# Two-layer transformer on one core: attention slots, broadcasts by transposes, a fused FFN tile end, and down matmuls in bursts

### Which function is being tuned?

```python
# layer 0
x = x + a_alpha * attention(ada_rmsnorm(x, t, attn_gamma_w, attn_beta_w), W_q, W_k, W_v, W_o)
x = x + f_alpha * (swiglu(ada_rmsnorm(x, t, ffn_gamma_w, ffn_beta_w)) @ out_w.T + out_b)
# layer 1
h = x * ((cond @ norm_w.T + 1.0)[:, None, :] * rsqrt(mean(x * x) + 1e-6))
val, gate = split(h @ up_w.T, 2)
h = val * gelu(gate)
scale = 127.0 / clip(max(abs(h), axis=-1), 1e-5)          # one per token
hq = clip(round(h * scale), -128, 127) / scale
y = hq @ weight_quant(down_w).T + x                       # down_w rounded to -1, 0, 1 times its mean
```

### What does the change do?

Four things are changed. (1) In attention the values of a batch stand in one slot instead of two halves, and the projections come in twos over six slots instead of threes over four. (2) A broadcast row is made by four transposes of a column that is repeated along the free dimension; the diagonals and the operations that built them go. (3) At the end of an FFN tile, one fused operation per bank replaces two; the bias times its factor is added to the residual beforehand, by ScalarE in step 10. (4) In the last stage the down matmuls come in four bursts of four blocks, after steps 5, 9 and 13 and after the last; q has eight slots instead of four; the output of tile t - 2 is evacuated in steps 1 to 4 of tile t, one bank per step; the scale rows are made ahead of step 1's values, and the norm begins at step 8 instead of 11, with two steps between sum and broadcast.

```diff
+BURST = 4
+C_NORM = 8
+Q_SLOTS = 2 * BURST
-VALUE_PARTS = ((0, 0), (0, 0), (0, 0), (0, 2), (0, 0), (2, 4), (0, 0), (0, 0))
-PROJECT = (3, 3, 3, 0, 0, 0, 0, 3)
+VALUE_PARTS = ((0, 0), (0, 0), (0, 0), (0, 0), (0, 4), (0, 0), (0, 0), (0, 0))
+PROJECT = (2, 2, 2, 2, 0, 2, 2, 0)
...
+        def replicate(pe, at, v):
+            for c in range(KT):
+                mm = pe.transpose(bank[at][:, 128 * c:128 * c + 128], v[:, c:c + 1].to_broadcast([128, 128]),
+                                  ident[:, :])
+            return mm
...
-            pool.wait_ge(s_nt, 12 * T + 12)
-            pool.tensor_tensor(rdiag[:, :, :], EYE, spread(r), ALU.mult).then_inc(s_rd, 1)
 
         def norm_rows(pe, T, at):
-            pe.wait_ge(s_rd, T + 1)
-            pe.matmul(bank[at][:, :], ones[:, :], rdiag[:, :, :].rearrange("p c q -> p (c q)"),
-                      start=True, stop=True).then_inc(s_nb, 1)
+            pe.wait_ge(s_nt, 12 * T + 12)
+            replicate(pe, at, nrm[:, 2]).then_inc(s_nb, 1)
...
             if after0:
-                at_least(pe, s_y, KT * t)
+                at_least(pe, s_xo, KT * t)
...
+                if j == 10:
+                    act_.wait_ge(s_xr, 16 * (T + 1))
+                    act_.wait_ge(s_modv, 4)
+                    for m in range(KT):
+                        act_.activation(xr[:, m], xr[:, m], ACT.Identity,
+                                        bias=fbias[:, t, m:m + 1]).then_inc(s_xb, 1)
...
             for m in range(KT):
-                at_least(dve, s_xo, KT * t + m)
-                dve.tensor_scalar(ytmp[:, :], bank[Y_BANK[m]][:, :], bo[:, m:m + 1], mod(t, F_A, m),
-                                  ALU.add, ALU.mult).then_inc(s_y, 1)
-                dve.wait_ge(s_y, KT * t + m + 1)
-                dve.tensor_tensor(xr[:, m], xr[:, m], ytmp[:, :], ALU.add).then_inc(s_xo, 1)
+                dve.scalar_tensor_tensor(out=xr[:, m], in0=bank[Y_BANK[m]][:, :], scalar=mod(t, F_A, m),
+                                         in1=xr[:, m], op0=ALU.mult, op1=ALU.add).then_inc(s_xo, 1)
...
+        def down_burst(pe, t, j0):
+            if j0 == 0:
+                pe.wait_ge(s_xo, KT * (B + t))
+            for j in range(j0, j0 + BURST):
+                pe.wait_ge(s_q, JT * t + j + 1)
+                for m in range(KT):
+                    mm = pe.matmul(bank[Y_BANK[m]][:, :], wdq[:, j, 128 * m:128 * m + 128], q[j % Q_SLOTS][:, :],
+                                   start=(j == 0), stop=(j == JT - 1))
+                mm.then_inc(s_D, 1)
...
                 gate_up(pe, s + 1, 1, par)
+            if prev:
+                pe.wait_ge(s_sc, 5 * (t - 1) + 5)
+                replicate(pe, C_BANK, ascale[:, 1]).then_inc(s_bs, 1)
+                replicate(pe, N_BANK, afac).then_inc(s_bf, 1)
+            if cur:
                 value_up(pe, s + 1, 1, par)
...
+            def step(j, p):
                 if cur:
+                    gate_up(pe, s + j, p, par)
+                    value_up(pe, s + j, p, par)
+                if prev and j % BURST == 1:
+                    down_burst(pe, t - 1, j - 1 - BURST)
+            for j in range(2, JT):
                 if norm:
+                    if prev and j == C_NORM:
                         pe.wait_ge(s_fc, t)
+                    norm_pe(pe, T + 1, j - C_NORM + 10, 12)
+                step(j, j % 2)
             if prev:
+                down_burst(pe, t - 1, JT - BURST)
...
+            if prev:
+                scales()
             if cur:
+                product(0, 0)
+                split_up_lo(dve, s + 2, 2, 0, rawC)
...
+            def step(j, p, ahead=True, end=False):
...
+                product(j, p)
                 if prev and ahead:
+                    quantise(j + 1, hid[:, j - 1])
...
+                maximum(j, p)
+                if prev and behind and j < KT + 1:
+                    output(t - 2, j - 1)
```

More of the change, by code:

```diff
@@ L867, in block @@
             return hid01[:, par, j] if isinstance(j, int) and j < 2 else hid[:, j - 2]
-        def down(pe, t, j, slot, first=False, last=False):
-            pe.wait_ge(s_q, JT * t + j + 1)
-            if first:
-                pe.wait_ge(s_y, KT * (B + t))
-            for m in range(KT):
-                mm = pe.matmul(bank[Y_BANK[m]][:, :], wdq[:, j, 128 * m:128 * m + 128], q[:, slot],
-                               start=first, stop=last)
-            mm.then_inc(s_D, 1)
+        def down_burst(pe, t, j0):
[7 more added lines that the diff above has]
+                mm.then_inc(s_D, 1)
         def pe_C(pe, t, par, prev=True, cur=True, norm=True):
@@ L896, in pe_C @@
                 gate_up(pe, s + 1, 1, par)
+            if prev:
[3 more added lines that the diff above has]
+            if cur:
                 value_up(pe, s + 1, 1, par)
-            def step(j, r, first=False):
+            def step(j, p):
                 if cur:
-                    gate_up(pe, s + j, r % 2, par)
-                if prev and first:
-                    pe.wait_ge(s_sc, 6 * (t - 1) + 5)
-                    pe.matmul(bank[C_BANK][:, :], ones[:, :], diag[0][:, :, :].rearrange("p c q -> p (c q)"),
-                              start=True, stop=True).then_inc(s_bs, 1)
-                    pe.wait_ge(s_sc, 6 * (t - 1) + 6)
-                    pe.matmul(bank[N_BANK][:, :], ones[:, :], diag[1][:, :, :].rearrange("p c q -> p (c q)"),
-                              start=True, stop=True).then_inc(s_bf, 1)
-                if cur:
-                    value_up(pe, s + j, r % 2, par)
-                if prev:
-                    down(pe, t - 1, j - 2, (r - 2) % 4, first=first)
-            step(2, 2, first=True)
-            with pe.Fori(0, 2) as i:
-                for r in range(4):
-                    step(4 * i + (3 + r), 3 + r)
-            for j in range(11, JT):
+                    gate_up(pe, s + j, p, par)
[3 more added lines that the diff above has]
+            for j in range(2, JT):
                 if norm:
-                    if prev and j == 11:
+                    if prev and j == C_NORM:
                         pe.wait_ge(s_fc, t)
-                    norm_pe(pe, T + 1, j - 1)
-                step(j, j)
+                    norm_pe(pe, T + 1, j - C_NORM + 10, 12)
+                step(j, j % 2)
             if prev:
-                down(pe, t - 1, JT - 2, 2)
-                down(pe, t - 1, JT - 1, 3, last=True)
+                down_burst(pe, t - 1, JT - BURST)
         def act_C(act_, t, par, prev=True, cur=True, norm=True):
@@ L944, in act_C, with dve_C, product @@
             step(1, 1)
-            if prev:
-                act_.wait_ge(s_bf, t)
-                act_.wait_ge(s_y, KT * (B + t - 1))
-                act_.activation(fac[:, :], bank[N_BANK][:, :], ACT.Copy).then_inc(s_fc, 1)
             for j in range(2, JT):
                 step(j, j % 2, end=(j == JT - 1))
+                if prev and j == KT + 2:
+                    act_.wait_ge(s_bf, t)
+                    act_.wait_ge(s_xo, KT * (B + t - 1))
+                    act_.activation(fac[:, :], bank[N_BANK][:, :], ACT.Copy).then_inc(s_fc, 1)
                 if norm:
-                    norm_act(act_, T + 1, 1 - par, j, t + 1, C_G, ZERO)
-        def dve_C(dve, t, par, prev=True, cur=True, norm=True):
+                    norm_act(act_, T + 1, 1 - par, j - C_NORM + 10, t + 1, C_G, ZERO)
+        def dve_C(dve, t, par, prev=True, cur=True, norm=True, behind=True):
             T, s = 2 * B + t, JT * (B + t)
-            def product(j, p, jp):
+            def product(j, p):
                 dve.wait_ge(s_act, s + j + 1)
                 dve.wait_ge(s_U, s + j + 1)
-                to = block(jp, par) if jp is not None else hid[:, j - 2]
-                if prev and not (isinstance(j, int) and j < 2):
+                if prev and j >= 2:
                     dve.wait_ge(s_q, JT * (t - 1) + j + 1)
-                dve.tensor_tensor(to, bank[U_BANK][:, :], act[:, p], ALU.mult).then_inc(s_mul, 1)
+                dve.tensor_tensor(block(j, par), bank[U_BANK][:, :], act[:, p], ALU.mult).then_inc(s_mul, 1)
             def maximum(j, p, first=False):
@@ L1038, in weights_quantise @@
                 dve.tensor_scalar(wdq[:, j], w, -ROUND, None, ALU.add).then_inc(s_wq, 1)
-            if cur:
-                product(0, 0, 0)
-                split_up_lo(dve, s + 2, 2, 0, rawC)
             if prev:
                 scales()
+            if cur:
+                product(0, 0)
+                split_up_lo(dve, s + 2, 2, 0, rawC)
             if not cur:
+                for m in range(KT):
+                    output(t - 2, m)
                 dve.wait_ge(s_bs, t)
@@ L1050, in dve_C @@
                     if j > 0:
-                        rounded(j - 1, (j - 1) % 4, block(j - 1, 1 - par), j > 4)
-                output()
+                        rounded(j - 1, block(j - 1, 1 - par))
+                for m in range(KT):
+                    output(t - 1, m)
                 return
@@ L1314, in _ @@
```

(2 more changed lines are left out.)

104 lines of the change are left out of this document (48 added, 56 removed).

### What does the profiler show before the change?

The page is one execution under the profiler, slowest core; times in us unless marked ns, Lnnn a source line. Parts: engine busy times, 40 slices in busy tenths (PEclk is TensorE's granted clock), DMA queues, the critical chain, the costliest instruction groups (busy, mean ns, idle before and its releaser), DMA issues.

```text
span 2896.9 us, 42408 instructions
## 1 busy us (share of the span) xinstructions
PE 2820.3 (97%) x14776; PEld 2204.9 (76%) x14826; DVE 1672.6 (58%) x2486; ACT 1377.4 (48%) x2592; POOL 560.5 (19%) x666
## 2 busy tenths in 40 slices
PE   7999999999999999999999999999999999999997
PEld 5777777777776878787888788888777777777774
DVE  4866866866867353535343544445666566566566
ACT  4866866866866343433344343434433433334331
POOL 2211211211211030202112120303213213213100
PEclk9999999999999999999999999999999999999999
DMA  5323323323325110101010100031101011011001
GB/s 169 83 78 106 81 74 97 94 74 89 99 76 177 71 52 0 51 0 51 0 51 0 51 14 36 25 134 51 44 29 44 0 44 43 0 44 44 0 30 44
DMA packets 51756, 163.11 MB, mean 56 GB/s; under 512 B 8608, under 2 KB 8608, under 8 KB 41888
## 3 DMA queue, kind: packets, MB, share of 16 engines
q1 hardware_dynamic: 51616, 161.26, 18.1%
HBM read 85.73 MB, written 25.17 MB: 38 GB/s over the span
## 4 chain that ended last, share of the span: by engine, by line
PE 80%; issue 12%; DVE 4%; POOL 3%; ACT 0%; DMA 0%; POOLq 0%; DVEq 0%; ACTq 0%; SPq 0%
PE bank L715 35%; PE bank L741 12%; PE bank L427 7%; PE bank L349 6%; PE bank L404 5%; PE bank L458 4%; PE bank L364 3%; PE bank L508 3%; PE bank L875 2%; DVE xr L844 1%; POOL ss L244 1%; PE bank L287 1%; DVE ytmp L841 1%; PE bank L250 1%; POOL sq L236 1%
## 5 line engine op out<-in xcount | busy, mean ns | idle before, releaser
L715 PE MATMUL bank<-h,up 128*128 128x512 f32 x6144 | 1477.7, 397 | 25.2 <-DVE hid L964 12.1
L715 PEld LDWEIGHTS bank<-h,up 128*128 128x128 f32 x6144 | 1157.5, 189 | 292.9 <-issue 16.5
L420 ACT ACTIVATE P<-bank,negmax 128x512 f32<-128x512 f32 x512 | 352.6, 690 | 146.6 <-DVE negmax L409 142.1
L409 DVE TENSOR_REDUCE negmax<-bank 128x1 f32<-128x512 f32 x512 | 350.0, 685 | 115.9 <-PE bank L404 111.7
L732 ACT ACTIVATE act<-bank 128x512 f32<-128x512 f32 x256 | 152.3, 595 | 486.4 <-PE bank L715 356.2
L741 PE MATMUL bank<-hidden,dn 128*128 128x512 f32 x1536 | 368.1, 389 | 0.0
L771 DVE TENSOR_TENSOR prod<-bank,act 128x512 f32<-128x512 f32 x128 | 88.5, 691 | 464.4 <-PE bank L715 464.4
L741 PEld LDWEIGHTS bank<-hidden,dn 128*128 128x128 f32 x1536 | 288.5, 188 | 60.6 <-issue 0.4
L427 PE MATMUL bank<-ident,P 128*128 128x128 f32 x2048 | 308.8, 273 | 3.2 <-DVE PT L441 1.7
L274 POOL TENSOR_TENSOR nrm<-nrm 128x4 f32<-128x4 f32 x72 | 29.9, 415 | 1449.3 <-DVE nrm L264 1445.5
L427 PEld LDWEIGHTS bank<-ident,P 128*128 128x128 f32 x2048 | 253.5, 141 | 59.0 <-issue 6.0
(11 more groups left out here) (108 smaller groups left out, 2844.7 us busy)
## 6 DMA issues: line engine op xcount, KB each, us to landing
QK<-stage SPq DMA_DIRECT2D x384, 128.0 KB, 2.3
xn<-x SPq DMA_DIRECT2D x24, 1024.0 KB, 4.9
xr<-x SPq DMA_DIRECT2D x24, 1024.0 KB, 4.8
x<-xr SPq DMA_DIRECT2D x16, 1024.0 KB, 3.9
rawB<-wB SPq DMA_DIRECT2D x16, 768.0 KB, 5.5
rawC<-wC SPq DMA_DIRECT2D x16, 512.0 KB, 3.3
out<-xr SPq DMA_DIRECT2D x7, 1024.0 KB, 3.9
rawD<-wD SPq DMA_DIRECT2D x8, 512.0 KB, 5.7
```

The costliest lines, as they stand in the source:

```text
L409: dve.reduce_max(negmax[:, n:n + 1], bank[S_BANK[n % 3]][:, :], AX.X, negate=True).then_inc(s_nm, 1)
L420: act_.activation(P[:, n % 4], bank[S_BANK[n % 3]][:, :], ACT.Exp, bias=negmax[:, n:n + 1], accum_out=sums[:, n // UN % 2, c:c + 1]).then_ ...
L715: mm = pe.matmul(bank[to][:, :], up[:, p, a, D * half + 128 * kt:D * half + 128 * kt + 128], h[:, par, c, kt], start=(k == 0), stop=(k == 11))
```

### How fast was the old version?

| | |
|---|---|
| median of 3 runs | 2896.01 us (2891.96 to 2896.26) |
| the profiled execution | 2898.66 us, span 2896.9 us |
| mean granted clock of TensorE | 0.993 |
| busy, share of the span | PE 97%, PEld 76%, DVE 58%, ACT 48%, POOL 19% |

### Did it help?

The edit saved 1.6% of the run time.

The changed kernel takes 2848.46 us, median of 4 runs (2848.21 to 2849.76), against 2895.11 us for the kernel before (4 runs, 2891.96 to 2896.26): a ratio of 0.984, 95% interval [0.9824, 0.9859]. The profiled execution took 2848.21, with a span of 2846.4, against 2898.66 of the profiled one before.

A forecast was written before the change was run, and what follows sets the result against it. TensorE was taken to bound all three stages; -17.0 (attention), -22.4 (FFN), -3.0 and -4.3 (last stage), -1.4 (tail) sum to -48.1 us from 2898.7: 2850.6, less 2.7 for the median: 2848, range 2824 to 2872 (own range 2836 to 2860).

The forecast's parts named there:

- Part 1: Attention slots: switches save 17.9 us, the norm-sum's wait 2.9, slot 12's new wait loses 7.2; with broadcasts 3.4, -17.0.
- the exponentials come late: Rival, attention: transposes wait for late exponentials; at 1.0 us in each of 64 groups of eight slots, 2912; chance 0.03.
- Part 2: Broadcasts by transposes: 0.42 us saved per norm, 3.4 in attention; last-stage waits of 2.60 and 0.29 for diagonals go.
- Part 3: FFN tile ends: fused operations remove the border gaps and clock falls, 19.0 us; with eight broadcasts, -22.4.
- Part 4: Last stage: first tile -3.0 us; the seven others -4.3 in sum, after two new stalls of 15.0 and 8.4.
- (a): Last stage, steps 0 to 4: DVE late, its SBUF-only operations meeting GpSimd's squares; 2.5 us in six tiles, 15.0 lost.
- (b): Last stage, earlier norm: steps 11 and 12 hold no burst, TensorE waits 1.4 us at a gate; six tiles, 8.4 lost.
- Tail: End of the kernel: of TensorE's 7.28 us idle, two diagonal builds of 0.69 go, -1.4.
- The last stage keeps its whole gain: Rival, last stage: DVE slips between GpSimd's operations and the later norm stall hides; 23.4 us less, 2825; chance 0.17.
- DVE loses the last stage: Rival, last stage: all eight DVE operations collide with GpSimd, 8.5 us instead of 2.5 in six tiles; 2884; chance 0.20.
- The slot change does nothing: Rival, attention: what is saved in switches is lost in chunks of two and waits; 2865; chance 0.08.
- The clock did not fall at the new transposes: Rival, new transposes: the clock falls at 32 places, 1.72 us each, 55 more, 2903; chance 0.02.

The follow-up runs named there:

- the first experiment: The changed kernel with attention's old slot plan (values in two halves in slots 3 and 5, projections in threes): 2858.54 us, ratio 0.9873.

### Why the prediction came out

*Total.* Forecast 2848, measured 2848.46. That it agrees to half a microsecond is luck, since not every step held. Attention fell short by 6.5, and the start of the program, the last stage and the tail gave more than forecast (1.65, 1.6 + 5.2 and 0.5; with the 0.2 that the FFN lacks, 8.8). The 1.65 of the start was put at nothing without a reason: eight broadcasts each were counted for attention and FFN, and the very first, ahead of them, was not. In all versions of the changed kernel the first weight projection starts at 25.48 to 25.65 instead of 27.75 (26.4 with doubled broadcasts); what of that arrives at the first scores varies, from 56.2 to 57.6 in eleven versions with the same start. Two more errors met at the end: the profiled execution fell by 50.4 instead of 48.1, and the median of the changed kernel lies 0.25 above its profile, where the forecast took off the 2.7 by which the median before lay below its own.

*Part 1, the step that failed.* Three of its terms held: a switch is worth 0.34 (slots 24 to 31 and 40 to 47, which meet no wait, went from 10.55 to 10.21 in sum), twos of projections cost nothing (a slot with two takes 1.13, of which scores and transposes are 0.67 and two matmuls 0.45), and the norm-sum's 0.36 went. The wait at slot 12 was sized at 0.9 and is 0.70 idle, 1.0 by the slot's length. The step that failed is the sum of -17.0: for what the new slots make late it has the term of slot 12 alone. Slots 19 and 35 lose 0.28 and 0.44 in each of the first seven tiles, 0.72 x 7 = 5.0 of the missing 6.5. In the first tile the scores of slot 3 wait 0.89 for the first exponential instead of 0.21, another 0.7; the rest is not assigned. The cause in slots 19 and 35 was named in the rival "the exponentials come late", where the short slots leave less time to ScalarE; that rival looked at one operation in one slot (1.1 to spare in slot 11) and at a uniform lateness. In the trace it is not the exponential but the evacuation, and in the changed kernel only where a norm operation and a staging copy stand ahead of it. That the cause is ScalarE's queue is shown from both sides: with these operations spread the two waits go; with them bunched three new ones come and that of slot 35 grows.

*Part 2.* Held, in size: 0.44 a row in the FFN (132.42 to 131.98), 0.43 by doubling. In attention with the old slots only 0.24 a tile of it showed (110.17 to 109.93), since the wait for ScalarE's copy took back 0.2 in slot 12. The wait of 2.60 in the first tile went.

*Part 3.* The sum held (22.2 against 22.4), its division is only partly shown. The fused operation lasts 0.74 to 0.75 in all 32 places, and the gap of 12.0 is its doing. The 6.8 for falls of the clock were counted as the gap's after-effect, and no fall is left now that no gap is; but the gap put back brought no fall. The gap put back was a little shorter (1.71 to 1.76 against 1.72 to 1.86 behind the first tile's). Whether the old falls hung on that stays open.

*Part 4.* The mechanism held in both stalls, sizes were off in both directions. (a) was put at 2.5 in six tiles and is 1.9 by the start times (0.46 + 1.15 idle) in five: the last tile has no next norm, so no squares to meet; 9.5 instead of 15.0. The collisions themselves were sized right: four at 0.8, 3.2, were forecast, and the rows show four worth 3.04. The kernel before had such meetings too, just ahead of its gap of 1.85 (the maximum, L973, at 2234.19 lasted 1.76 instead of 0.68), which the forecast's account of that gap left out. (b) was put at 1.4 and is 1.9 in six tiles (1.76 idle): 11.4 instead of 8.4. The gap of 1.85 was in six tiles and not in seven, 11.1 instead of 13.0. Two falls of the clock in the old tiles, 3.0 us, weren't counted and are gone. With these sizes the step's sum is -7.9 where -4.3 was forecast; of the -9.5 measured the remaining 1.6 is not assigned. In the first tile 1.0 of an idle border went besides the 3.0.

The rule of the Trainium skill cited there (SBUF - State Buffer, "Who interferes with whom") agrees with the rows: beside GpSimd's operations the DVE operations with two SBUF inputs lasted up to 2.30 instead of 1.22, and those with an input from PSUM kept their 0.67 to 0.69. The forecast counted the rounding among the operations that can collide, although it has one input alone, from SBUF; the rows bear that out, 1.16 instead of 0.43.

*Tail.* The size nearly held (1.9 against 1.4), the account didn't. The wait of 7.28 ahead of the rows became 1.40 there and 6.31 ahead of the down matmuls, because the output of tile 6 now stands between the scales and the quantisation on DVE. So TensorE idles 0.4 more, and the gain is that of the two broadcasts, 3.79 before (2869.68 to 2873.47) and 1.09 after.

*The rivals.* "The last stage keeps its whole gain" and "DVE loses the last stage" both fell: of the eight operations that could collide, four did. "The slot change does nothing" fell by the first experiment. The clock did not fall at the new transposes, of which there are 40 places and not 32 (24 norms, 16 scale rows): the granted clock is 1.00 in every attention window. The Trainium skill (TensorE: Matmul & The Clock Gate, Part 4) holds that transposes don't engage the full clock. In this kernel's attention, where transposes stand between matmuls in every slot, nothing of that shows; what a stretch of transposes alone would get, no run here shows.

### What carries over to other kernels?

When slots are re-cut, walk the other engines' queues through every slot of the new order, not only through the one where a dependency is known: a queue that kept up with even slots may be late behind its extra work where the new slots are short. A forecast made of sums of gains and waits can land on the total with its terms off in both directions; compare stage by stage before believing it. Where a change leaves stalls of known cause, look for a small shift in the schedule for each: three such shifts were worth 29 us more here, on top of the 47 of the change, and others lost time because they made another queue late.

### What did the runs show of the hardware?

Gaps of the same length brought a fall of TensorE's granted clock at one place and none at another. At the FFN borders before, four gaps of 1.77 to 1.86 us brought one each, and those of 1.48 and 1.72 none; with the old tile end put back, six gaps of 1.48 to 1.76 brought none. That looks like an order by length, but in the last stage before, of six gaps of 1.85 two brought a fall and four didn't, and in the changed kernel none of six of 1.76 did. In the first tile of the last stage, eight versions (the changed kernel and seven of the experiments) have a gap of 2.53 to 2.54 at the same place: in four of them a fall came with it, in four none. The length of a gap alone thus didn't decide. Nor did a fall cost the same everywhere: 1.7 in an FFN tile, 1.5 in a last-stage tile, and 0.6 in that first tile (96.3 with one, 95.7 without, where no edit touched it). The forecast had priced the falls of the FFN as a part of the gap.
